# Loop heads on an instruction page, and a branch hint at the start of each turn, in a deformable convolution with a mixture of experts

## The diff under test

All nine loops are made by one helper. It gives the loop an option by which each turn opens with a hint of the branch that closes the turn, and an option that puts the head of the loop in slot 0 of an instruction page. The bodies of the loops are the same as before.

```diff
+        def turned(e, first, end):
+
+            return nc.Fori(first, end, engines=(e.engine,), hint_back_edge=True, head_slot={e.engine: 0})
+
...
-            with sp.Fori(A_PEEL // 2, G // 2 - 1) as two:
+            with turned(sp, A_PEEL // 2, G // 2 - 1) as two:
...
-            with sp.Fori(2, G - 1) as i:
+            with turned(sp, 2, G - 1) as i:
...
-            with pool.Fori(1, G) as i:
+            with turned(pool, 1, G) as i:
...
-            with act.Fori(A_PEEL // 2, G // 2) as two:
+            with turned(act, A_PEEL // 2, G // 2) as two:
...
-            with act.Fori(3, G - 1) as i:
+            with turned(act, 3, G - 1) as i:
...
-            with dve.Fori(A_PEEL // 2, G // 2) as two:
+            with turned(dve, A_PEEL // 2, G // 2) as two:
...
-            with dve.Fori(2, G) as i:
+            with turned(dve, 2, G) as i:
...
-            with pe.Fori(A_PEEL // 2, G // 2) as two:
+            with turned(pe, A_PEEL // 2, G // 2) as two:
...
-            with pe.Fori(2, G) as i:
+            with turned(pe, 2, G) as i:
```

## The program it belongs to

```python
x = x + _L0_conv_ref(_ln_c(x), L0_conv_weight, L0_conv_bias, L0_conv_offset_w, L0_conv_offset_b)
t = _to_tokens(x)
t = t + _L0_ffn_ref(_ln_t(t), L0_ffn_router_w, L0_ffn_w1, L0_ffn_b1, L0_ffn_w2, L0_ffn_b2)
x = _from_tokens(t, x)

# in the convolution
for dy, dx in ((0, 0), (0, 1), (1, 0), (1, 1)):
    ...
    vals = jax.vmap(gather_one)(xf, idx)
    sampled = sampled + vals * (w * valid)[:, None]
out = jnp.einsum('bckhw,ock->bohw', sampled, weight.reshape(weight.shape[0], C, KK))

# in the experts
for e in range(E):
    h = jax.nn.gelu(tokens @ w1[e] + b1[e], approximate=False)
    y = h @ w2[e] + b2[e]
    out = out + combine[:, e:e + 1] * y
```

## Baseline

| | |
|---|---|
| median of three runs | 3117.02 us (3114.91 to 3119.06) |
| profiled execution: own time, span | 3118.87 us, 3117.1 us |
| TensorE busy | 3006.4 us (96%) |
| VectorE busy | 2775.7 us (89%) |
| ScalarE busy | 2097.4 us (67%) |
| GpSimd busy | 1544.4 us (50%) |
| TensorE, VectorE busy between 1300.00 and 1386.80 us | 86.17 us, 80.19 us |
| granted TensorE clock in that stretch | 1.00 of full speed |
| TensorE busy between 100 and 150 us (first stage) | 49.77 us |
| chain of work that ended last | TensorE 75%, VectorE 12%, issue 6%, SyncE's queue 3% |

### One profiled run, no edit

One profiled execution on the slowest core, in us unless ns is written; L12 is line 12 of the kernel. 1 busy time (PEld: TensorE's weight loads), 2 busy tenths in 40 slices (PEclk: granted clock), 3 DMA queues, 4 the chain that ended last, 5 costly groups with the idle time before them and its releaser, 6 DMA issues.

```text
span 3117.1 us, 73604 instructions
## 1 busy us (share of the span) xinstructions
PE 3006.4 (96%) x22880; PEld 2798.6 (90%) x22880; DVE 2775.7 (89%) x7881; ACT 2097.4 (67%) x3882; POOL 1544.4 (50%) x1166
## 2 busy tenths in 40 slices
PE   6995899999999999999999999999999999999998
PEld 6995799999999999999999999999999999999997
DVE  5786999999999999999999999999999999999984
ACT  6663667666776766766776766676667676667664
POOL 0003655555555555555555556555555555555540
PEclk9997899999999999999999999999999999999999
DMA  8886866777767677777777677777777767767740
GB/s 253 240 234 212 299 227 227 231 238 230 231 232 230 225 235 226 227 231 237 230 231 232 229 233 230 225 229 231 238 231 231 228 230 232 233 222 229 237 162 14
DMA packets 247924, 702.90 MB, mean 225 GB/s; under 512 B 41387, under 2 KB 74947, under 8 KB 247499
## 3 DMA queue, kind: packets, MB, share of 16 engines
q0 software_dynamic: 165888, 604.05, 59.6%
q1 hardware_dynamic: 81995, 98.33, 10.5%
HBM read 647.41 MB, written 54.87 MB: 225 GB/s over the span
## 4 chain that ended last, share of the span: by engine, by line
PE 75%; DVE 12%; issue 6%; SPq 3%; ACT 2%; DMA 2%; DVEq 0%; ACTq 0%
PE ps L958 22%; PE ps L973 20%; PE ps L989 18%; PE ps L930 9%; DVE samp L696 5%; DVE moe L725 3%; PE ps L1030 2%; SPq L264 2%; DMA sets<-xc 1%; DVE sT_lo L702 1%; DVE h_lo L714 1%; PE ps L1042 1%; PE ps L883 1%; PE ps L943 1%; ACT moe L453 1%
## 5 line engine op out<-in xcount | busy, mean ns | idle before, releaser
L355 POOL DMA_INDIRECT work<-table,set_a x576 | 734.9, 1276 | 902.3 <-DVE samp L696 547.6
L355 POOL DMA_INDIRECT work<-table,set_b x576 | 807.1, 1401 | 566.9 <-DVE samp L696 440.0
L958 PE MATMUL ps<-cw,sT_hi 128*128 128x256 f32 x4608 | 871.5, 286 | 0.0
L537 ACT ACTIVATE sT_hi<-ps 128x512 fp32r<-128x512 f32 x576 | 343.8, 597 | 751.3 <-PE ps L930 751.2
L958 PEld LDWEIGHTS ps<-cw,sT_hi 128*128 128x128 f32 x4608 | 742.3, 190 | 40.4 <-DVE sT_lo L702 1.8
L973 PE MATMUL ps<-tnT_hi,big 128*128 128x512 f32 x2048 | 768.6, 416 | 1.8 <-ACT moe L500 1.8
L989 PE MATMUL ps<-big,h_hi 128*128 128x256 f32 x4096 | 746.5, 280 | 6.0 <-DVE moe L725 5.9
L696 DVE SCALAR_TENSOR_TENSOR samp<-work,set_a,samp 128x256 f32<-128x256 f32 x1728 | 718.8, 478 | 13.9 <-ACT samp L441 10.6
L696 DVE SCALAR_TENSOR_TENSOR samp<-work,set_b,samp 128x256 f32<-128x256 f32 x1728 | 719.0, 479 | 3.1 <-ACT samp L441 1.6
L958 PE MATMUL ps<-cw,sT_lo 128*128 128x256 f32 x2304 | 653.5, 284 | 0.0
L989 PEld LDWEIGHTS ps<-big,h_hi 128*128 128x128 f32 x4096 | 634.0, 188 | 13.1 <-issue 5.4
(11 more groups left out here) (115 smaller groups left out, 3317.8 us busy)
## 6 DMA issues: line engine op xcount, KB each, us to landing
table<-work SPq DMA_DIRECT2D x128, 256.0 KB, 4.3
work<-in_x SPq DMA_DIRECT2D x32, 512.0 KB, 4.9
xc<-in_x SPq DMA_DIRECT2D x32, 512.0 KB, 4.4
out<-moe SPq DMA_DIRECT2D x64, 256.0 KB, 2.8
work<-table,set_a POOLq DMA_INDIRECT x576, 5.2
work<-table,set_b POOLq DMA_INDIRECT x576, 5.7
moe<-in_w SPq DMA_DIRECT2D x2, 2048.0 KB, 8.8
sets<-xc SPq DMA_DIRECT2D x32, 90.0 KB, 4.1
```

The source lines that it names most:

```text
L355: pool.indirect_dma_start(out=work[:, n % SLOTS, :], out_offset=None, in_=table_flat, in_offset=bass.IndirectOffsetOnAxis(ap=set_sb[n // H ...
L537: act.activation(sT_hi[:, m % 2, :, :, :].rearrange("p q k n -> p (q k n)"), bank(m % 2), ACT.Copy).then_inc(s_shi, 1)
L958: ins = pe.matmul(ps[:, 2 + j // 2, (j % 2) * C:(j % 2 + 1) * C], h[:, m % 2, q, k, :], cw[:, t, k, part * C:(part + 1) * C], start=False, ...
```

## Forecast, written ahead of the run

TensorE was taken to bound the second stage and SyncE's successive DMA issue the first. Terms of -2 us (SyncE's edge), +1 us (hints) and about +0.5 us (filling) sum close to nothing: 3116 us, range 3106 to 3129 us.

## Timing with the edit

Change in run time: +0.35%.

The kernel takes 3126.98 us (3124.01 to 3130.88, seven runs) against 3117.0 us of the kernel before (3114.91 to 3119.06, seven runs): a ratio of 1.0035, with a 95% interval of 1.0024 to 1.0046. It is slower by about 10 us. The profiled execution has a span of 3125.2 us, 8.1 us longer than that of before; those 8.1 us are what the two traces can explain.

The account below looks back on a forecast made before the run.

Parts of the forecast that it names:

- No gain in the long second stage: Second stage: TensorE sets the pace, busy 86.17 us of each 86.80 us turn; the hint was given nothing, at most 19 us.
- a stall might hide behind queued matmuls: Second stage, TensorE's back edge: any sequencer stall there is hidden by queued matmuls, so nothing is left to remove.
- A gain of 2 us at SyncE's turn in the first stage: First stage, SyncE's back edge: removing 0.23 and 0.14 us of issue on eleven turns gives 4 us; half, 2 us, likelier.
- VectorE's and the weight loads' waits for nothing visible: First stage: a back edge shows as 10 VectorE waits, 4.7 us in all, and 13 weight-load waits, 7.9 us in all.
- Filling ahead of the loop heads, +0.5 us: Padding ahead of the placed loop heads: partly hidden, adding about +0.5 us.
- Hints, +1 us at a few hundredths each: One added hint per turn and engine: a few hundredths of a microsecond on about 30 TensorE or VectorE turns, 1 or 2 us.

## Looking back

### Why the prediction was wrong

The change makes the kernel 10 us slower (3126.98 against 3117.0 us, ratio 1.0035) because engines stand still for 1.6 to 7 us at single instruction packets where they did not stand still before, and no packet came inside the long loops that could be saved. About half comes from where the loop heads are put, which adds eight packets (41 before, 49 after): with the heads placed and no hints, the kernel took 5.9 us more. The other half comes from the hints, with which the packets are as many (41) but none comes on q8 while TensorE's first-stage loop runs: with hints and nothing placed it took 5.4 us more.

- **The forecast was 3116 us and no change.** The time lies inside the range of 3106 to 3129 us, but 11 us above the forecast, and slower by over 0.2% had been given only 0.23.
- **No gain in the long second stage: right.** The turn is 86.80 us before and after, with TensorE busy 86.17 and 86.16 us of it. The reason given, that a stall might hide behind queued matmuls, is not shown and was not needed: between 600 and 2900 us the kernel before has not one instruction packet, so none was there for the change to spare.
- **A gain of 2 us at SyncE's turn in the first stage: near the size, of little use.** From the end of the store of the sets to the start of the next load SyncE takes 1.05 us where its loop turns back, and 0.46 us where it does not. With the change it takes 0.91 us, which is 1.4 us over ten turns. It is not the hint alone that does it: 0.91 us with hints alone, 0.81 us with the heads alone placed. No run shows that the gain reaches the end, and the costs below are larger. VectorE's and the weight loads' waits for nothing visible stayed nearly as they were (4.7 and 7.9 us before, 4.4 and 7.2 us after).
- **Filling ahead of the loop heads, +0.5 us: the step that failed.** No run shows this term: the records have nothing executed between the one more branch of each placed loop and its first turn. What the runs show in its place is an instruction packet more for each placed loop but TensorE's second, and waits after some of these branches. In the changed kernel SyncE did nothing for 7 us, TensorE waited 2.0 us and VectorE 2.3 us at their loops' first turn. Not all of it lasts: TensorE ran 3.0 us behind the kernel before at 75 us and 1.1 us at 230 us. But VectorE's entry into the second stage costs 1.2 to 1.4 us for good in each kernel that places that loop, and TensorE fell 3.1 us behind around GpSimd's entry; with GpSimd's loop alone changed the kernel took 3.1 us more (0.3 to 5.9 us).
- **The upper end of the range, 3129 us: 2 us above the time.** No run shows a ground for it. Where TensorE enters the second stage it has no wait for nothing visible, and VectorE's entry costs 1.2 to 1.4 us.
- **Hints, +1 us at a few hundredths each: the other step that failed.** The size of one hint was right, 0.03 to 0.06 us in the records, which is 0.9 to 1.8 us on 30 turns, though the turn of 86.80 us does not show it. What was put at nothing is what a hint costs after the loop: the q8 packet of the first turn (77.4 us in the kernel before) is not there, and with hints alone two come between 238 and 246 us instead of one. With hints alone VectorE waited 3.8 us and TensorE 2.4 us soon after the first stage's loops; in the changed kernel TensorE waited 1.9 us there and VectorE did not. ScalarE waited 1.6 us after its second loop in the changed kernel and has no such wait without hints. With hints in the first stage's loops alone the kernel took 3.6 us more.

What stays open: that the hint puts off the packet with the code behind the loop is read from packet counts and from waits that go with them, and no run shows what a packet holds. The waits are less regular than the packets. After the first stage TensorE's matmuls waited 1.9 to 2.4 us in four of the five kernels with hints there, and VectorE 3.5 to 3.8 us only in the two of them whose heads are not placed; no kernel without hints there has a wait of over 0.2 us like these. How much of a wait reaches the end varies from run to run in the first 300 us. In GpSimd's loop hint and place were not told apart. The granted clock does not order the kernels: over the first 400 us it was 0.92 before, 0.91 in the changed kernel, and 0.93 both with hints alone and with the heads alone placed, which are slower than the kernel before.

### What to carry to other kernels

Look for instruction packets in the steady part of the trace before touching a loop's place or its branch. Where there were none here, between 600 and 2900 us, hints and placed heads left the turn at 86.80 us. In this kernel a placed head cost a wait at entry and a hint one after the exit, some 1 to 4 us each on an engine with little slack, against 0.14 to 0.24 us saved at each of SyncE's turns back. Where they came in each turn, the place was worth 47 us: with the first stage's loops alone changed, VectorE's unchanged second loop had five packets per turn and the kernel took 3167.39 us; placing that one loop brought it back to 3120.51 us. So place the loop that needs it, and look again at every later loop of the same engine when code ahead of it changes.

### What the runs showed of the hardware that was not expected

- VectorE's second loop kept its source and cost 1.8 us more per 86.80 us turn (49.1 us of lag over 28 turns) by its place alone: 130 instruction packets between 600 and 2900 us against none, five per turn, with VectorE waiting 2.3 us at the head. Placing that loop took the packets away.
- At the first branch to a placed loop head, SyncE stood still for 6.3 to 7.3 us in the first stage (in the changed kernel at a DMA share of 0.90), GpSimd for 2.2 to 4.4 us, TensorE for 2.0 to 4.1 us in the first stage and VectorE for 2.1 to 2.3 us in the second.
- Hints of 0.03 to 0.06 us each cost more than their own time: 3.6 us in the first stage's loops alone, where they sum to at most 0.7 us on an engine (12 turns). With them no q8 packet came while TensorE's first-stage loop ran (in none of five kernels, against one in each of the three without, beside the packet at entry), and single waits of 1.1 to 3.8 us followed. They came after the exit and not at it: ScalarE's 20 us after its last turn in the changed kernel and 38 us after it with hints alone.
- SyncE's turn back in the first stage had a price of its own that the change lowered. The distance from a store to the next load was 1.05 us at it and 0.46 us inside a turn; at the turn back it was 0.81 us with the head placed and 0.91 us with a hint, alone or beside the placed head.
